# Two-layer graph network: the last stage's values reordered, a root per block, and seven residual additions made by accumulating DMA

**Profiler page.** The page is one execution under the profiler, slowest core; times in us unless marked ns, Lnnn a source line. Parts: engine busy times, 40 slices in busy tenths (PEclk is TensorE's granted clock), DMA queues, the critical chain, the costliest instruction groups (busy, mean ns, idle before and its releaser), DMA issues.

```text
span 259.1 us, 4873 instructions; the slowest of 8 cores (257.6 to 259.1 us)
## 1 busy us (share of the span) xinstructions
PE 245.4 (95%) x1422; PEld 233.1 (90%) x1422; DVE 167.4 (65%) x512; ACT 113.6 (44%) x211; POOL 100.2 (39%) x117
## 2 busy tenths in 40 slices
PE   5999999999999999999999999999999999999930
PEld 5998899889999889999898999999999999999920
DVE  1644774345758143659547898836886767879884
ACT  2453325752176522176543236745366644343200
POOL 2198007744059900057540012496009762420000
PEclk9999999999999999999999999999999999999985
DMA  6997008923000200000011000000000000000321
GB/s 142 288 323 243 0 1 221 281 76 110 8 3 0 91 0 3 1 0 4 0 44 51 0 0 0 4 0 3 0 1 4 0 1 3 1 3 0 127 76 41
DMA packets 4729, 13.94 MB, mean 54 GB/s; under 512 B 608, under 2 KB 2656, under 8 KB 4448
## 3 DMA queue, kind: packets, MB, share of 16 engines
q1 hardware_dynamic: 4272, 13.05, 16.7%
q10 hardware_dynamic: 432, 0.59, 0.8%
HBM read 12.06 MB, written 1.57 MB: 53 GB/s over the span
## 4 chain that ended last, share of the span: by engine, by line
PE 87%; DVE 6%; issue 4%; POOL 1%; DVEq 0%; ACT 0%; POOLq 0%; ACTq 0%
PE ring L694 15%; PE ring L696 15%; PE ring L695 14%; PE score L694 6%; PE score L695 6%; PE score L696 6%; PE score L1005 3%; PE ring L751 3%; PE ring L750 3%; PE ring L754 3%; PE ring L910 3%; PE score L999 1%; PE ring L838 1%; PE ring L825 1%; PE ring L844 1%
## 5 line engine op out<-in xcount | busy, mean ns | idle before, releaser
L397 POOL TENSOR_TENSOR td<-td,adjt 128x512 f32<-128x512 f32 x13 | 16.7, 1300 | 78.8 <-ACT td L516 78.8
L391 POOL TENSOR_TENSOR d_lo<-td,d_hi 128x512 fp32r<-128x512 f32 (+1 forms) x22 | 30.3, 1395 | 14.4 <-ACT d_hi L545 14.4
L694 PE MATMUL ring<-w_hi,ht_hi 128*128 128x384 f32 x93 | 31.5, 339 | 0.0
L696 PE MATMUL ring<-w_hi,ht_lo 128*128 128x384 f32 x93 | 31.3, 337 | 0.0
L695 PE MATMUL ring<-w_lo,ht_hi 128*128 128x384 f32 x93 | 31.1, 335 | 0.0
L1308 DVE TENSOR_TENSOR mix<-ring,mix 128x512 fp32r<-128x512 f32 x24 | 15.8, 688 | 23.2 <-ACT mix L474 23.2
L694 PE MATMUL score<-mix,ht_hi 128*128 128x384 f32 (+1 forms) x96 | 29.9, 312 | 0.1
L696 PE MATMUL score<-mix,ht_lo 128*128 128x384 f32 (+1 forms) x96 | 29.6, 308 | 0.0
L695 PE MATMUL score<-mix,ht_hi 128*128 128x384 f32 (+1 forms) x96 | 29.6, 308 | 0.0
L694 PE MATMUL ring<-hl_hi,d_hi 128*128 128x386 f32 x84 | 28.6, 341 | 0.0
L696 PE MATMUL ring<-hl_hi,d_lo 128*128 128x386 f32 x84 | 28.5, 340 | 0.0
(11 more groups left out here) (182 smaller groups left out, 607.4 us busy)
## 6 DMA issues: line engine op xcount, KB each, us to landing
w_stage<-in_w SPq DMA_DIRECT2D x7, 576.0 KB, 4.5
adjt<-in_adjt SPq DMA_DIRECT2D x2, 1024.0 KB, 9.8
adjn<-in_adj SPq DMA_DIRECT2D x2, 640.0 KB, 11.8
vec<-in_vec SPq DMA_DIRECT2D x1, 960.0 KB, 13.2
xres<-in_x SPq DMA_DIRECT2D x2, 384.0 KB, 8.0
out<-xres SPq DMA_DIRECT2D x1, 768.0 KB, 3.9
out<-xres SPq DMA_DIRECT2D x4, 192.0 KB, 2.1
adjt<-in_w SPq DMA_DIRECT2D x1, 576.0 KB, 10.1
```

What stands on the lines that cost most here:

```text
L391: pool.tensor_tensor(d_lo[:, J, 0:w], td[:, J, 0:w], d_hi[:, J, 0:w].bitcast(F32), ALU.subtract).then_inc(weight_lo, 1)
L397: pool.tensor_tensor(td[:, J, 0:S], td[:, J, 0:S], adjt[s % 2][:, J, :], ALU.mult).then_inc(weight_done, 1)
L694: pe.matmul(dst, a[0], b[0], start=start, stop=False, skip_group_check=onto_seed)
L696: return pe.matmul(dst, a[1], b[0], start=False, stop=stop, skip_group_check=onto_seed)
```

**Old kernel.**

| | before |
|---|---|
| time, median of 3 runs | 260.99 us (260.86 to 261.04) |
| the profiled execution's own time | 260.77 us |
| its span (slowest core) | 259.1 us |
| spans of the eight cores | 257.6 to 259.1 us |
| granted TensorE clock, mean of a core | 0.984 to 0.989 |
| TensorE matmul busy | 245.4 us, 95% |
| VectorE busy | 167.4 us, 65% |
| ScalarE busy | 113.6 us, 44% |
| GpSimd busy | 100.2 us, 39% |

**Computes.**

```python
h = jnp.maximum(_layernorm(x, axis=-1), 0.0)
u = jnp.einsum('bld,bmd->blm', h, h) / jnp.sqrt(jnp.asarray(d, h.dtype))
p = jax.nn.softmax(u, axis=-1)
delta = p * adjacency
attn = delta / (jnp.sum(delta, axis=2, keepdims=True) + 1e-10)
h_left = jnp.einsum('bld,ed->ble', h, W_left) + b_left
h_self = jnp.einsum('bld,ed->ble', h, W_self) + b_self
h_right = jnp.einsum('bld,ed->ble', h, W_right) + b_right
attn_left = jnp.where(j > i, attn, 0.0)
attn_right = jnp.where(j < i, attn, 0.0)
diag_a = jnp.diagonal(attn, axis1=1, axis2=2)
ctx = jnp.einsum('blm,bmd->bld', attn_left, h_left) + diag_a[..., None] * h_self + jnp.einsum('blm,bmd->bld', attn_right, h_right)
mu = jnp.mean(ctx, axis=-1, keepdims=True)
var = jnp.mean(jnp.square(ctx - mu), axis=-1, keepdims=True)
o = (ctx - mu) / jnp.sqrt(var + LN_EPS) * gamma + beta
x = x + jax.nn.relu(o)
```

**Modification.** The order of the ring becomes: all four `hr` of stage 5, then `hs` and `c` block by block. Each block of the second graph takes its own root. The residual rows are stored to the output early (all four blocks of the first graph, three of the second); VectorE stops at the affine pass for these seven blocks, ScalarE applies the relu in place, and GpSimd issues a transfer that adds the rows to the output in memory. The last block still goes the old way, with VectorE's addition and a store by SyncE.

```diff
--- before.py
+++ after.py
@@ -43,11 +43,12 @@
 
 V_LIN, V_LN_A, V_LN_B, V_LEFT, V_RIGHT, V_SELF, V_GAMMA, V_BETA = 0, 2, 3, 4, 5, 6, 7, 8
 
-LOW_STEPS = (2, 2, 3)
-
 DVE_WEIGHTS = [(2, 3), (3, 2), (3, 3)]
 
 DVE_SPLITS = [(3, 2), (3, 3)]
+
+
+SUMMED = (NB, NB - 1)
 
 
 def ring_jobs():
@@ -76,8 +77,9 @@
     add("hs", 4, [NB - 1])
     add("hl", 5, range(NB))
     add("c", 4, range(NB))
+    add("hr", 5, range(NB))
     for b in range(NB):
-        for name in ("hr", "hs", "c"):
+        for name in ("hs", "c"):
             add(name, 5, [b])
     return {job: n for n, job in enumerate(order)}
 
@@ -87,7 +89,7 @@
 
 
 SEEDS = ([("hl", 3, k) for k in range(NB)] + [("hr", 4, k) for k in range(NB)] + [("hs", 4, k) for k in range(NB)] +
-         [("hr", 5, 0), ("hs", 5, 0), ("hr", 5, 1), ("hs", 5, 1), ("hr", 5, 2), ("hs", 5, 2), ("hr", 5, 3), ("hs", 5, 3)])
+         [("hr", 5, k) for k in range(NB)] + [("hs", 5, k) for k in range(NB)])
 
 
 def value_number(s, name, k):
@@ -231,6 +233,10 @@
         max_ready = sem("max_ready")
         out_ready = [sem(f"out_ready{x}") for x in range(2)]
         out_done = sem("out_done")
+        base_stored = sem("base_stored")
+        base_added = sem("base_added")
+        normed = sem("normed")
+        last_ready = sem("last_ready")
         dve_chain = sem("dve_chain")
         pool_chain = sem("pool_chain")
 
@@ -347,12 +353,15 @@
             for n in range(5, 9):
                 load_w(n)
 
-            sp.wait_ge(out_ready[0], NB)
-            sp.dma_start(out[0].rearrange("(b p) h -> p b h", p=P), xres[0][:, :, :]).then_inc(out_done, 16)
-            for b in range(NB):
-                sp.wait_ge(out_ready[1], b + 1)
-                sp.dma_start(out[1, b * P:(b + 1) * P, :], xres[1][:, b, :]).then_inc(out_done, 16)
-            sp.wait_ge(out_done, 16 * (1 + NB))
+            for x in range(2):
+                sp.wait_ge(pre_scaled, prenorms(4 + x))
+                sp.dma_start(out[x, 0:SUMMED[x] * P, :].rearrange("(b p) h -> p b h", p=P), xres[x][:, 0:SUMMED[x], :]
+                             ).then_inc(base_stored, 16)
+            sp.wait_ge(last_ready, 1)
+            sp.dma_start(out[1, SUMMED[1] * P:S, :], xres[1][:, SUMMED[1], :]).then_inc(out_done, 16)
+            sp.wait_ge(base_stored, 16 * 2)
+            sp.wait_ge(base_added, 16 * sum(SUMMED))
+            sp.wait_ge(out_done, 16)
 
 
         @block.gpsimd
@@ -447,6 +456,13 @@
                 weights_lo(4, J)
             for J in range(NB):
                 weights_lo(5, J)
+
+            pool.wait_ge(base_stored, 16 * 2)
+            for x in range(2):
+                for b in range(SUMMED[x]):
+                    pool.wait_ge(out_ready[x], b + 1)
+                    pool.dma_start(out[x, b * P:(b + 1) * P, :], rows_of[4 + x][:, b, :],
+                                   accum_op=ALU.add).then_inc(base_added, 16)
 
 
         @block.scalar
@@ -677,15 +693,33 @@
                 exp_of(5, J)
             for J in range(NB):
                 weight_hi_of(5, J)
-                if J in (1, 2):
-                    seed(("hr", "hs")[J - 1], 5, 0)
-            for b in range(NB):
-                values_hi(5, "hr", hr_hi[1], [b])
-                if b < NB - 1:
-                    seed("hr", 5, b + 1)
-                self_values(5, [b])
-                if b < NB - 1:
-                    seed("hs", 5, b + 1)
+                if J > 0:
+                    seed("hr", 5, J - 1)
+            def relu_rows(s, b):
+
+                act.wait_ge(normed, count(s - 4, b))
+                act.activation(rows_of[s][:, b, :], rows_of[s][:, b, :], ACT.Relu).then_inc(out_ready[s - 4], 1)
+
+            values_hi(5, "hr", hr_hi[1], [0])
+            seed("hr", 5, 3)
+            values_hi(5, "hr", hr_hi[1], [1])
+            seed("hs", 5, 0)
+            values_hi(5, "hr", hr_hi[1], [2])
+            values_hi(5, "hr", hr_hi[1], [3])
+            seed("hs", 5, 1)
+            self_values(5, [0])
+            seed("hs", 5, 2)
+            relu_rows(4, 0)
+            relu_rows(4, 1)
+            self_values(5, [1])
+            seed("hs", 5, 3)
+            relu_rows(4, 2)
+            relu_rows(4, 3)
+            self_values(5, [2])
+            relu_rows(5, 0)
+            self_values(5, [3])
+            relu_rows(5, 1)
+            relu_rows(5, NB - 2)
 
 
         @block.tensor
@@ -1048,8 +1082,8 @@
             context(4, [2])
             turn(5, 3)
             context(4, [3])
+            values(5, "hr", 1)
             for b in range(NB):
-                values(5, "hr", 1, [b])
                 values(5, "hs", 2, [b])
                 context(5, [b])
 
@@ -1078,9 +1112,9 @@
                 for _ in chain_of_steps:
                     pass
 
-            def rsqrt(y, c=slice(0, NB)):
-
-                u, t, p = uvar[:, c], nt[:, c], q2[:, c]
+            def rsqrt(y):
+
+                u, t, p = uvar, nt, q2
                 yield from steps(dve.tensor_scalar(y.bitcast(I32), u.bitcast(I32), -0.5, RSQRT_GUESS, ALU.mult, ALU.add))
                 yield from steps(dve.tensor_tensor(t, y, y, ALU.mult))
                 yield from steps(dve.tensor_tensor(t, t, u, ALU.mult))
@@ -1253,32 +1287,23 @@
 
             def soft_block(b):
 
+                c = slice(b, b + 1)
                 yield from soft_row(5, b)
-                if b == 0:
-                    centre(5, b)
-                    return
-                bs = (0, 1) if b == 1 else (b,)
-                c = slice(bs[0], b + 1)
                 variance = mark(soft_variance(c))
                 centred = centre(5, b)
                 dve.wait_ge(dve_chain, variance)
-                yield from rsqrt(ctx_rs[:, c], c) if b == 1 else rsqrt_column(ctx_rs[:, c], c)
+                yield from rsqrt_column(ctx_rs[:, c], c)
                 dve.wait_ge(dve_chain, centred)
-                shifted = [mark(affine(5, j)) for j in bs]
-                yield
-                for j, done in zip(bs, shifted):
-                    dve.wait_ge(dve_chain, done)
-                    add_rows(5, j).then_inc(out_ready[1], 1)
+                if b < NB - 1:
+                    affine(5, b).then_inc(normed, 1)
+                    return
+                yield from steps(affine(5, b))
+                add_rows(5, b).then_inc(last_ready, 1)
 
             def first_graph_rows():
 
-                normed = []
                 for b in range(NB):
-                    normed.append(mark(affine(4, b)))
-                    yield
-                for b in range(NB):
-                    dve.wait_ge(dve_chain, normed[b])
-                    add_rows(4, b).then_inc(out_ready[0], 1)
+                    affine(4, b).then_inc(normed, 1)
                     yield
 
             def feature_pre(s, k):
@@ -1529,15 +1554,19 @@
             scaling = soft_scale()
             next(scaling)
             centre(4, NB - 1)
+            for _ in range(3):
+                next(scaling)
+            values_lo(5, "hr", hr_lo[1], hr_hi[1], [1])
             finish(scaling)
             dve.wait_ge(dve_chain, last_sums)
             first_rows = first_graph_rows()
+            next(first_rows)
+            values_lo(5, "hr", hr_lo[1], hr_hi[1], [2])
+            next(first_rows)
+            values_lo(5, "hr", hr_lo[1], hr_hi[1], [3])
+            finish(first_rows)
             for b in range(NB):
-                for step, _ in enumerate(soft_block(b)):
-
-                    next(first_rows, None)
-                    if b < NB - 1 and step == LOW_STEPS[b]:
-                        values_lo(5, "hr", hr_lo[1], hr_hi[1], [b + 1])
+                finish(soft_block(b))
 
 
 def kernel(x, adj, L0_gnn_W_left, L0_gnn_W_right, L0_gnn_W_lin, L0_gnn_b_lin, L0_gnn_ln_a, L0_gnn_ln_b,
```

**Forecast.** VectorE, not TensorE, was taken to set the end: 235.9 + 3 x 4.75 + 5.5 = 255.65 us against 256.74, about 1.1 us gained, 1.0 after some new wait. Predicted 260.0 us, range 259.3 to 262.0.

**After the run.** The edit hardly moved the run time (-0.39%).

| | before | after |
|---|---|---|
| time, median of 4 runs each | 260.96 us | 260.03 us (259.75 to 260.05) |
| ratio after / before | | 0.9961, 95% interval 0.9948 to 0.9974 |
| span of the profiled execution | 259.1 us | 258.5 us |
| VectorE busy | 167.4 us | 165.8 us |
| ScalarE busy | 113.6 us | 116.7 us |

The kernel is 0.93 us faster, 0.4%. The forecast was 260.0 us.

What follows compares the result with a forecast made beforehand.

Steps and rivals of the forecast that it cites:

- VectorE's stream sets the end, not TensorE: End of kernel: last matmul over at 249.3 us, VectorE's normalisation ends at 256.74, then a 192 KB store takes about 2.1.
- VectorE takes up the second graph's block 0 at 235.9 us: VectorE after the first graph's root (about 232.3 us): low halves and four affine passes, then block 0 at about 235.9.
- Blocks of 4.75 us and a last one of 5.5: Second graph on VectorE: three blocks without addition at 4.75 us, the last 5.5, ending at 255.65 against 256.74.
- The sum: VectorE's stream from the first graph's root to its end: about 1.1 us gained, 1.0 after some new wait.
- a new wait: Unplaced allowance for some new wait, taking the gain from about 1.1 us to 1.0.
- The low halves made early: Right values of all four blocks first on TensorE, so low halves no longer delay a context; matmuls end near 248.1 us.
- The additions at 0.5 us each: Seven row additions taken out of VectorE's stream, at 0.5 us each.
- The last accumulating transfer issued at about 251.2 us and landing within 6.5 us: GpSimd's last transfer: may take 6.5 us, three times a plain store, before it counts; final store lands near 257.8.
- The queueing that was named as a way to a slower time: Accumulating transfers go one after the other and queue up, moving the end to about 262 us; slower overall 0.24.

**Why the prediction was right, and what its sum did not show.**

The main cause: VectorE's stream of normalisation runs past TensorE's last matmul and sets the end, and seven residual additions were taken out of it. With the additions alone moved to accumulating transfers, in the old order and with the joint root, the kernel took 259.24 us against 260.94 before. With the additions put back on VectorE, in the new order and with a root per block, it took 263.49 us against 260.03. So the additions are worth 1.7 us in the old arrangement and 3.5 in the new one, and the new arrangement (right values first, a root per block) does not help: it takes back 0.8 us of the gain, and without the additions moved it cost 2.55 us.

All kernels side by side, counted from the first matmul of the right values of the last stage ("VectorE's chain" below is the third column):

| kernel | last matmul ends after | VectorE's last addition ends after | time |
|---|---|---|---|
| before | 24.44 us | 31.85 us | 260.94 to 260.96 us |
| after: additions moved, new order, root per block | 23.43 us | 31.09 us | 260.03 us |
| additions on VectorE, new order, root per block | 23.40 us | 34.35 us | 263.49 us |
| additions moved, old order, joint root | 23.53 us | 29.73 us | 259.24 us |
| additions moved, old order, root per block | 23.76 us | 30.49 us | 259.51 us |
| additions moved, new order, joint root | 23.40 us | 31.30 us | 260.12 us |

The time follows the third column and not the second. TensorE ends 0.7 to 1.0 us earlier in every changed kernel, the slowest among them.

Point by point:

- That VectorE's stream sets the end, not TensorE: right. After the change no block of VectorE waits for a context, and the last addition ends at 256.22 us, 7.7 us after the last matmul at 248.56.
- That VectorE takes up the second graph's block 0 at 235.9 us: measured 236.08, in an execution whose stage starts 0.24 us later.
- Blocks of 4.75 us and a last one of 5.5: measured 4.76, 4.77, 5.11 and 5.50. Block 2 holds a wait of 0.40 us on VectorE that the prediction did not have, so VectorE's chain became 0.76 us shorter and not 1.09. The sum had left only 0.1 us for a new wait. The two profiled executions themselves differ by 0.72 us (260.77 and 260.05), as their chains do; that the medians differ by 0.93 us and so come this close to the forecast of 1.0 is in part luck.
- The low halves made early, so that no context waits: true (the last context had waited 0.70 us for one, and TensorE waits no more), and worth nothing at the end, which VectorE sets. The context's wait is gone as well with the additions alone moved, in the old order.
- The additions at 0.5 us each: put back, the three of the second graph cost 0.66 us a block (5.42 for an undisturbed block against 4.76) and the four of the first 1.26 together (6.68 for block 0 against 5.42), because those fill gaps between dependent steps. The sum took whole blocks from the trace, with and without an addition, so it did not hang on the 0.5 us.
- The last accumulating transfer issued at about 251.2 us and landing within 6.5 us: it was issued at 252.11, 0.9 us later than forecast, and landed 3.4 us after that, and the store of the last block is what SyncE waits for last. The queueing that was named as a way to a slower time does occur (the fourth transfer goes out 4.9 us after its rows are ready), but the last transfer lands 2.6 us before the final store. With the additions alone moved there was less room: the last transfer was issued 3.2 us after its rows were ready and landed 0.6 us before the store, which itself took 2.6 us to land in place of 1.9.
- What the sum did not show: it netted the moved additions and the new arrangement in one figure. The total came close, but one of its two parts was a loss. The additions alone gave a VectorE chain 1.36 us shorter than the changed kernel's, and 259.24 us; of the 1.36 us, 0.60 go with the order and 0.76 with the root per block.

The Trainium skill, page "DMA: Bandwidth & Descriptors", section "SWDGE vs HWDGE vs iDMA", states that an accumulate during a DMA goes only through the software path from GpSimd. The trace agrees: a software queue appears with 1,008 packets, and GpSimd is busy 6.2 us longer. The same page of the Trainium skill, section "Anatomy of one DMA — SWDGE (gpsimd) path", gives a transfer of that path about 2.0 us plus its bytes at 436 GB/s, which makes an estimate of 2.45 us for 192 KB. The accumulating ones measured here landed in 4.1 and 4.4 us in the median, and the measurement decides.

**What to carry to other kernels.**

When one engine's stream runs past all others at the end, price each part of a change on that stream by itself: a gain and a loss in one sum can both be right and hide that half of the change should be left out. A residual that is ready long before the end can be stored early and the late term accumulated in memory, which takes the addition off the last engine; leave the very last block on the plain path, since an accumulating transfer lands later than a store of the same size (4.4 us against 1.9 here; the last block was not tried the other way). Count when the earlier transfers land: here the fourth and the seventh went out only after all before them had landed.

**What was not expected of the hardware.**

- GpSimd's transfers are held at issue in a fixed pattern. In all four kernels with accumulating transfers of 192 KB, on all eight cores, the fourth is issued 0.26 us after the third has landed, although its rows were ready long before (4.9 us in the changed kernel). The seventh never goes out sooner than 0.26 us after the sixth has landed: in the changed kernel that is 0.7 us after its rows are ready, with the additions alone moved 3.2 us. What the limit is, room for descriptors or another, was not tried.
- VectorE holds one wait longer than its usual one, once in this stage of each of the five kernels other than the one before, on all eight cores at the same instruction: 0.40 us after the change, and 0.54 us instead of 0.18 in the kernel with no accumulating transfer at all. The DMA traffic of the additions is thus not its cause. The instruction differs from kernel to kernel, but it is always the 956th that the trace records for VectorE, waits on semaphores counted. In the kernel before, the 956th also starts 0.42 us after the one ahead of it, under a pass of 0.61 us that hides it. So the wait goes with the place in the stream of instructions; what happens at that place stays open.
